# Score passes as pairs of 64-row matmuls, and a causal mask moved from TensorE to GpSimd, in a transformer layer

## The chip, the cores and the metric

One NeuronCore of a Trainium2 chip runs the kernel. The metric is the device time of one execution in microseconds (us), as a median over runs; lower is better. TensorE does the matmuls, VectorE, ScalarE and GpSimd (POOL in the profile) work on what it leaves in the eight PSUM banks, and DMA queues move data to and from memory.

## The reference

Four batches of 256 tokens, width 512, 32 query heads and 8 key/value heads of size 16. Causal attention, a residual and a layer norm, then a quantised feed-forward part with a second residual and layer norm:

```
q, k, v = x@Wq+bq, x@Wk+bk, x@Wv+bv            # 32 query heads, 8 key/value heads, 16 wide
scores  = q @ k.T / sqrt(16); later keys are masked with -inf
o       = softmax(scores) @ v;  x = layernorm(x + o@Wo + bo)
inter   = silu(x/128 @ w_gate.T) * (x/128 @ w_up.T)     # 1376 wide
q8      = trunc(clip(inter*128)); out = trunc(clip(q8 @ w_down.T * 128))
x       = layernorm(x + out)
```

## The kernel before

All matmuls that must be exact are made of hi and lo parts. For attention the parts are stacked: a query head is 64 rows of `QT` (hi, hi, lo, and 16 rows that carry the row maximum), a key head 64 rows of `KT`. Two query heads lie in one 128-row column block of `QT`: an even head in rows 0 to 63, an odd one in rows 64 to 127. `KT` has two copies of each key head: copy 0 fills rows 0 to 63 and copy 1 rows 64 to 127, and the other half of each copy is zero.

The attention loop has 32 steps, one for each batch and key/value head (four query heads). Its pieces run in a software pipeline, and the code writes their order out by hand, engine by engine. In loop step i TensorE does:

- `scores0(i)`: scores of the first 128 queries, in bank 0, on top of a mask that is itself a matmul (`identity_bf` times `later_keys`);
- `scores1(i)`: scores of the second 128 queries, banks 1 and 2, one 512-column matmul each (two heads by 256 keys), and a 256-column mask matmul behind each;
- every fourth step `transpose_maxima`: VectorE has reduced the scores to row maxima (`maxima0`, `maxima1`); they are turned, split in hi and lo by VectorE (`split_maxima`) and sent by SP with four DMAs into the spare rows of `QT`;
- `scores_t(i - LAG2)`: the scores again, transposed (keys on partitions) and less their maximum: banks 3 and 4 hold the first 128 keys with all 256 queries for the even heads and for the odd ones, bank 5 the last 128 keys with the last 128 queries; each has a mask matmul (`early_queries`). ScalarE takes the exponentials into `probs` (`probabilities`, three instructions);
- `pv(i - LAGV)`: probabilities times values, in four 32-column tiles of the array, bank 6; ScalarE copies it out (`copy_o`);
- `transpose_o(i - LAGT)`: turned back in bank 7, and normalised by VectorE (`normalise_o`).

LAG2, LAGV, LAGT are 6, 7 and 8. Between steps lie the projections of later batches (`qkv_behind`), the transposes of their stacks (`stacks_behind`) and, from step 33 on, the output projection (`project_behind`). ScalarE issues the loads of `w_o` and of `x` at step 22. GpSimd makes the constants at the start and later the lo parts of stacks and weights. After the loop comes the feed-forward part, which the change doesn't touch. All matmuls go through one helper, `mm`, so they share one line.

## Time and profile before

| | us |
|---|---|
| median of 3 runs | 378.83 (378.73 to 379.14) |
| profiled execution, first to last instruction (span) | 376.8 |
| TensorE busy | 362.8 |
| VectorE busy | 221.3 |
| ScalarE busy | 173.1 |
| GpSimd busy | 87.4 |

The profile is of one execution. Of that execution the span is known, and no time beside it; the median of the runs lies 2.0 us above the span, which is what surrounds the instructions. Busy times are sums over the whole span and say nothing of a single stage. A matmul's row has a start and a modelled duration; matmuls overlap in it, so how long one keeps the array is read from start to start.

### The profile page before, as it was taken

What the parts mean: (1) busy time and instruction counts of PE and PEld (TensorE: products, weight loads), DVE (VectorE), ACT (ScalarE), POOL (GpSimd) and SP (SyncE); (2) the same over time, 40 slices, a digit from 0 to 9 for tenths busy, and PEclk for the clock granted to TensorE, in tenths of its full rate; (3) what the DMA queues carried; (4) which work ended last, traced back from release to release, by engine and by line L of the source; (5) the groups of instructions that cost most, each with busy time, mean ns of one, the idle gap of its engine ahead of it and who ended that gap; (6) DMA issues with size and microseconds to landing.
All of it is one profiled execution on the core that took longest, in us unless ns stands there. A gap on an engine that the chain in (4) does not pass through costs nothing.

```text
span 376.8 us, 6131 instructions
## 1 busy us (share of the span) xinstructions
PE 362.8 (96%) x2267; PEld 281.0 (75%) x2288; DVE 221.3 (59%) x462; ACT 173.1 (46%) x313; POOL 87.4 (23%) x74
## 2 busy tenths in 40 slices
PE   7998999999999999999999999999999999999993
PEld 4886866677766766667777788888888888888882
DVE  3778676777447685753558755434533543456666
ACT  5567435566345756693443443224343432223332
POOL 9715320000011001594000132244443223000000
PEclk9999999999999999999999999999999999999997
DMA  7500000000000095000000052222012200001012
GB/s 260 201 0 0 2 4 6 0 5 2 5 0 5 0 312 198 6 3 3 2 0 0 2 169 86 83 83 81 26 60 83 83 0 0 2 0 50 36 56 83
DMA packets 8921, 18.82 MB, mean 50 GB/s; under 512 B 960, under 2 KB 2240, under 8 KB 8896
## 3 DMA queue, kind: packets, MB, share of 16 engines
q1 hardware_dynamic: 7328, 15.34, 11.7%
q10 hardware_dynamic: 1568, 3.15, 2.5%
q8 instruction: 16, 0.26, 0.3%
q14 instruction: 9, 0.07, 0.1%
HBM read 16.12 MB, written 2.10 MB: 48 GB/s over the span
## 4 chain that ended last, share of the span: by engine, by line
PE 90%; DVE 4%; DMA 2%; ACT 1%; issue 1%; SPq 1%; DVEq 0%
PE bank L385 80%; PE bank L434 5%; PE bank L523 3%; DMA wqkv_raw<-w_qkv 1%; DMA QT<-max_rows 1%; PE bank L542 1%; PE bank L568 1%; DVE qkv_rows L903 1%; SPq L271 1%; PE bank L479 0%; DVE stats L1091 0%; DVE y L1089 0%; DVE neg_max L925 0%; DVE mag L1037 0%; DVE q_int L1086 0%
## 5 line engine op out<-in xcount | busy, mean ns | idle before, releaser
L385 PE MATMUL bank<-x1T_hi,gate_up_hi 128*128 128x512 f32 x176 | 68.7, 390 | 0.6 <-issue 0.6
L385 PE MATMUL bank<-x1T_hi,gate_up_lo 128*128 128x512 f32 x176 | 68.5, 389 | 0.0
L385 PE MATMUL bank<-x1T_lo,gate_up_hi 128*128 128x512 f32 x176 | 68.5, 389 | 0.0
L751 ACT ACTIVATE probs<-bank 128x512 f32<-128x512 f32 x96 | 50.4, 598 | 38.7 <-PE bank L385 38.6
L1048 DVE TENSOR_TENSOR val<-silu_g,bank 128x512 f32<-128x512 f32 x22 | 15.1, 687 | 60.1 <-PE bank L385 58.1
L385 PE MATMUL bank<-QT,KT 128*128 128x256 f32 (+1 forms) x128 | 44.4, 419 | 0.5 <-DMA QT<-max_rows 0.5
L933 DVE TENSOR_REDUCE neg_max<-bank 128x2 f32<-128x512 f32 x64 | 40.9, 678 | 2.3 <-PE bank L385 2.3
L364 POOL TENSOR_TENSOR gate_up_lo<-gate_up_raw,gate_up_hi 128x1024 fp32r<-128x1024 f32 x11 | 27.2, 2482 | 63.2 <-ACT gate_up_hi L762 63.2
L833 ACT ACTIVATE sign<-val 128x512 bf16<-128x512 f32 x22 | 13.9, 631 | 60.2 <-DVE val L1048 60.2
L385 PE MATMUL bank<-KT,QT 128*128 128x512 f32 (+1 forms) x128 | 39.6, 409 | 1.3 <-DVE qkv_rows L903 1.3
L385 PEld LDWEIGHTS bank<-x1T_hi,gate_up_hi 128*128 128x128 f32 x176 | 33.0, 188 | 7.6 <-issue 1.0
L385 PEld LDWEIGHTS bank<-x1T_hi,gate_up_lo 128*128 128x128 f32 x176 | 33.1, 188 | 6.9
L385 PEld LDWEIGHTS bank<-x1T_lo,gate_up_hi 128*128 128x128 f32 x176 | 33.0, 188 | 6.8
L385 PE MATMUL bank<-w_down_hi,inter_q 128*128 128x512 f32 (+1 forms) x99 | 35.3, 365 | 0.0
L385 PE MATMUL bank<-w_down_lo,inter_q 128*128 128x512 f32 (+1 forms) x99 | 35.2, 365 | 0.0
L337 POOL TENSOR_TENSOR q_stack<-qkv_rows,q_stack 128x512 fp32r<-128x512 f32 x8 | 10.4, 1294 | 80.2 <-ACT q_stack L720 80.2
L385 PE MATMUL bank<-probs,v_ones 128*32 128x128 f32 (+1 forms) x512 | 27.4, 332 | 0.0
L950 DVE RECIPROCAL inv_sum<-bank 128x8 f32<-128x8 f32 x32 | 6.6, 207 | 33.8 <-PE bank L523 33.8
L385 PEld LDWEIGHTS bank<-QT,KT 128*128 128x128 f32 x128 | 24.8, 194 | 2.1 <-DMA QT<-max_rows 0.7
L385 PE MATMUL bank<-later_keys,identity_bf 128*128 128x256 bf16 (+1 forms) x78 | 23.4, 301 | 1.6 <-DVE neg_max L925 1.6
L385 PEld LDWEIGHTS bank<-KT,QT 128*128 128x128 f32 x128 | 22.9, 192 | 2.4 <-DVE neg_max L933 0.7
L385 PE MATMUL bank<-early_queries,identity_bf 128*128 128x256 bf16 (+1 forms) x93 | 24.4, 313 | 0.0
(109 smaller groups left out, 641.6 us busy)
## 6 DMA issues: line engine op xcount, KB each, us to landing
gate_up_raw<-w_gate_up SPq DMA_DIRECT2D x11, 512.0 KB, 3.5
w_down_raw<-w_down SPq DMA_DIRECT2D x11, 256.0 KB, 3.8
x<-x_tok ACTq DMA_DIRECT2D x1, 2048.0 KB, 12.5
out<-y SPq DMA_DIRECT2D x8, 256.0 KB, 2.0
wqkv_raw<-w_qkv SPq DMA_DIRECT2D x4, 384.0 KB, 5.0
xT_raw<-xT SPq DMA_DIRECT2D x1, 1024.0 KB, 4.9
wo_raw<-w_o ACTq DMA_DIRECT2D x1, 1024.0 KB, 5.2
xT_raw<-xT SPq DMA_DIRECT2D x4, 128.0 KB, 5.1
```

The lines of the kernel that those rows point to most:

```text
L271: sp.dma_start(QT[row:row + 1, 2 * g0:2 * g0 + UH // 2, cols].bitcast(F32), max_rows[j:UH:2, u % 2, r, :].bitcast(F32)).then_inc(max_in, 16)
L337: nc.gpsimd.tensor_tensor(q_stack[:, par, :, 2 * HD:EXTRA].bitcast(F32R), q, q_stack[:, par, :, 0:HD], ALU.subtract).then_inc(q_lo, 1)
L364: nc.gpsimd.tensor_tensor(gul[:, slot], gu_raw[:, slot], guh[:, slot].bitcast(F32), ALU.subtract).then_inc(gu_lo, 1)
L385: return nc.tensor.matmul(out, lhsT, rhs, start=start, stop=stop, skip_group_check=shared)
L434: last = nc.tensor.transpose(bank[ring(tt)[j % 3]][:, k * P:(k + 1) * P], src, identity[:, :])
L523: last = nc.tensor.transpose(bank[7][:, qt * P:(qt + 1) * P], o_cols[:, s % 2, qt * P:(qt + 1) * P], identity[:, :])
L542: last = nc.tensor.transpose(bank[ot_bank(tt)][:, c * P:(c + 1) * P], o_tok[:, tt, c * P:(c + 1) * P], identity[:, :])
L751: nc.scalar.activation(dst, src, ACT.Exp, scale=SCALE).then_inc(exp_done, 1)
L833: nc.scalar.activation(sign[:, k % 2, :], val[:, k % 2, :], ACT.Sign).then_inc(sign_done, 1)
L933: nc.vector.tensor_reduce(neg_max[:, u, 1, REP * v + 2 * a:REP * v + 2 * a + 2], bank[1 + a][:, :].rearrange("p (h k) -> p h k", h=2), AX. ...
L950: nc.vector.reciprocal(inv_sum[:, :, :], o[:, :, :, HD]).then_inc(sum_inv, 1)
L1048: nc.vector.tensor_tensor(val[:, k % 2, :], silu_g[:, k % 2, :], bank[2 * k + 1][:, :], ALU.mult).then_inc(val_done, 1)
```

## The change

The second-half scores (`scores1`) no longer multiply all 128 rows with a zero half. Each 512-column matmul becomes two of 256 columns, and each of these uses 64 rows: rows 0 to 63 of the array for the even head, into bank 1, and rows 64 to 127 for the odd head, into bank 2. The two 256-column masks stay, behind the four. Both banks are waited for together. VectorE writes the maxima with a stride of two, since a bank now holds heads of one parity.

The transposed scores of banks 3 and 4 (`scores_t`) become such a pair too, of 512 columns each. Their mask matmuls and bank 5's go. Bank 5's own matmuls stay on the full array. GpSimd sets the masked probabilities to zero after the exponentials, by one select per step over 1024 columns (`mask_probs`), and `pv` waits for it. `probs` gets a third buffer, LAGV and LAGT grow by one, the GpSimd work on `w_o` and `x` is spread over the steps from 26 and from 30 on, and two weight casts on ScalarE (`GU_AT`) move from steps 30 and 31 to 38 and 39. The tile `early_queries` goes.

```diff
--- before.py
+++ after.py
@@ -58,7 +58,7 @@
     EXTRA = 3 * HD
-    LAG2, LAGV, LAGT = 6, 7, 8
+    LAG2, LAGV, LAGT = 6, 8, 9
     SCALE = float(HD) ** -0.5
@@ -107,12 +106,12 @@
                 v_ones = sb("v_ones", [P, TT, KV, 2 * HD], F32)
-
-                probs = sb("probs", [P, 2, 3, REP, P], F32)
+                o_cols = sb("o_cols", [P, 2, T], F32)
+                inv_sum = sb("inv_sum", [P, 2, REP], F32)
+
+                probs = sb("probs", [P, 3, 3, REP, P], F32)
                 neg_max = sb("neg_max", [P, 2, 2, UH], F32)
                 max_rows = sb("max_rows", [UH, 2, 2, T], F32R)
-                o_cols = sb("o_cols", [P, 2, T], F32)
-                inv_sum = sb("inv_sum", [P, 2, REP], F32)
                 w_raw = sb("wqkv_raw", [P, C, QKV], F32)
@@ -204,7 +203,8 @@
-        GU_AT = range(STEPS - 2, STEPS)
+        GU_AT = range(STEPS + LAG2, STEPS + LAG2 + 2)
+        BO_AT = STEPS - 2
         WO_AT = range(STEPS - 2 - C, STEPS - 2)
@@ -341,21 +338,38 @@
-            for tt in range(TT):
-                stack_lo(tt)
-                if tt == TTH - 1:
-                    for c in range(C):
-                        pool.wait_ge(x_hi, C + 1 + c + 1)
-                        nc.gpsimd.tensor_tensor(xl[:, c, :], x_raw[:, c, :], xh[:, c, :].bitcast(F32),
-                                                ALU.subtract).then_inc(x2_lo, 1)
-            for c in range(C):
+            def mask_probs(e):
+                pool.wait_ge(exp_done, 3 * (e + 1))
+                diagonal = probs[:, e % 3, 0:2].rearrange("p k h q -> p (k h) q")
+                nc.gpsimd.affine_select(out=diagonal, in_=diagonal, compare_op=ALU.is_ge, fill=0.0, base=0,
+                                        pattern=[[0, 2 * REP], [1, P]], channel_multiplier=-1).then_inc(masked, 1)
+
+            def wo_lo_part(c):
                 pool.wait_ge(wo_hi, c + 1)
...
                                         ALU.subtract).then_inc(wo_lo, 1)
-            pool.wait_ge(x1_in, 16)
-            pool.wait_ge(bias_in, 32)
-            for tt in range(TT):
+
+            def x_plus_bo(tt):
+                if tt == 0:
+                    pool.wait_ge(x1_in, 16)
+                    pool.wait_ge(bias_in, 32)
                 nc.gpsimd.tensor_tensor(x1[:, tt, :], x1[:, tt, :], bo_rows[:, :], ALU.add).then_inc(x_bo, 1)
+
+            for tt in range(TTH):
+                stack_lo(tt)
+            for c in range(C):
+                pool.wait_ge(x_hi, C + 1 + c + 1)
+                nc.gpsimd.tensor_tensor(xl[:, c, :], x_raw[:, c, :], xh[:, c, :].bitcast(F32),
+                                        ALU.subtract).then_inc(x2_lo, 1)
+            for i in range(STEPS + LAG2):
+                if i >= LAG2:
+                    mask_probs(i - LAG2)
+                if i in qkv_behind:
+                    stack_lo(qkv_behind[i])
+                if i in WO_AT:
+                    wo_lo_part(i - WO_AT[0])
+                if 0 <= i - BO_AT < TT:
+                    x_plus_bo(i - BO_AT)
@@ -460,12 +474,15 @@
                     wait_copied(stacks_behind[s - 1], 3)
                     wait_copied(stacks_behind[s - 1])
+                if s:
+                    pe.wait_ge(max1, 2 * s)
                 for c in range(2):
-                    if s:
-                        pe.wait_ge(max1, 2 * s - 1 + c)
-                    mm(bank[1 + c][:, :], QT[:, 2 * g + c, bh * T + P:bh * T + T], KT[:, :, g, bh * T:bh * T + T],
-                       True, False, True)
-                    mm(bank[1 + c][:, :].rearrange("p (h k) -> p h k", h=2)[:, :, P:T], identity_bf[:, :],
+                    for a in range(2):
+                        rows = slice(a * W4, (a + 1) * W4)
+                        mm(bank[1 + a][:, c * T:(c + 1) * T], QT[rows, 2 * g + c, bh * T + P:bh * T + T],
+                           KT[rows, a, g, bh * T:bh * T + T], c == 0, False, True)
+                for a in range(2):
+                    mm(bank[1 + a][:, :].rearrange("p (h k) -> p h k", h=2)[:, :, P:T], identity_bf[:, :],
                        later_keys[:, 0:2, :], False, True, True).then_inc(s1_done, 1)
@@ -484,31 +501,29 @@
                 pe.wait_ge(max_in, 64 * (s // UNIT + 1))
                 q = QT[:, 2 * g:2 * g + 2, bh * T:bh * T + T]
+                if s:
+                    pe.wait_ge(exp_done, 3 * (s - 1) + 2)
+                else:
+                    pe.wait_ge(kv_biased, 6)
                 for a in range(2):
-                    if s:
-                        pe.wait_ge(exp_done, 3 * (s - 1) + a + 1)
-                    elif a == 0:
-                        pe.wait_ge(kv_biased, 6)
-                    mm(bank[3 + a][:, :], KT[:, a, g, bh * T:bh * T + P], q, True, False, True)
-                    mm(bank[3 + a][:, :].rearrange("p (h c q) -> p h c q", h=2, c=2)[:, :, 0, :], identity_bf[:, :],
-                       early_queries[:, 0:2, :], False, True, True).then_inc(st_done, 1)
+                    rows = slice(a * W4, (a + 1) * W4)
+                    mm(bank[3 + a][:, :], KT[rows, a, g, bh * T:bh * T + P], q[rows], True, True, True).then_inc(st_done, 1)
                 if s:
                     pe.wait_ge(exp_done, 3 * s)
-                mm(bank[5][:, :], identity_bf[:, :], early_queries[:, :, :].rearrange("p h q -> p (h q)"), True, False, True)
                 for a in range(2):
-                    last = mm(bank[5][:, a * T:(a + 1) * T], KT[:, a, g, bh * T + P:bh * T + T], q[:, :, P:T], False, a == 1, True)
+                    last = mm(bank[5][:, a * T:(a + 1) * T], KT[:, a, g, bh * T + P:bh * T + T], q[:, :, P:T], a == 0, a == 1, True)
                 last.then_inc(st_done, 1)
 
...
 
                 b, g, bh = at(s)
-                pe.wait_ge(exp_done, 3 * (s + 1))
+                pe.wait_ge(masked, s + 1)
                 if s:
                     pe.wait_ge(o_out, s)
                 for j in range(REP):
-                    mm(bank[6][32 * j:32 * j + 32, 0:T], v_ones[:, 2 * b, g, :], probs[:, s % 2, 0:3:2, j, :], True, False, True)
+                    mm(bank[6][32 * j:32 * j + 32, 0:T], v_ones[:, 2 * b, g, :], probs[:, s % 3, 0:3:2, j, :], True, False, True)
                 for j in range(REP):
-                    last = mm(bank[6][32 * j:32 * j + 32, P:T], v_ones[:, 2 * b + 1, g, :], probs[:, s % 2, 1, j, :],
+                    last = mm(bank[6][32 * j:32 * j + 32, P:T], v_ones[:, 2 * b + 1, g, :], probs[:, s % 3, 1, j, :],
                               False, True, True)
                 last.then_inc(pv_done, 1)
@@ -737,11 +752,11 @@
             def probabilities(e):
-                p = probs[:, e % 2]
+                p = probs[:, e % 3]
                 for a in range(3):
                     act.wait_ge(st_done, 3 * e + a + 1)
-                    if a == 0 and e >= 2:
-                        act.wait_ge(pv_done, e - 1)
+                    if a == 0 and e >= 3:
+                        act.wait_ge(pv_done, e - 2)
                     if a < 2:
@@ -930,7 +945,7 @@
                     dve.wait_ge(s1_done, 2 * s + a + 1)
-                    nc.vector.tensor_reduce(neg_max[:, u, 1, REP * v + 2 * a:REP * v + 2 * a + 2],
+                    nc.vector.tensor_reduce(neg_max[:, u, 1, REP * v + a:REP * (v + 1):2],
                                             bank[1 + a][:, :].rearrange("p (h k) -> p h k", h=2),
...
```

What this makes of a steady step on TensorE. In the rows bank0 is `scores0`, bank1 and bank2 are `scores1`, bank3 to bank5 are `scores_t`; `KT` or `QT` named first is what moves through the array. Before:

```order
L385 MATMUL bank0<-later_keys,identity_bf 128x512
L385 MATMUL bank0<-KT,QT 128x256 x2
L385 MATMUL bank1<-KT,QT 128x512
L385 MATMUL bank1<-later_keys,identity_bf 128x2x128
L385 MATMUL bank2<-KT,QT 128x512
L385 MATMUL bank2<-later_keys,identity_bf 128x2x128
L385 MATMUL bank3<-QT,KT 128x512
L385 MATMUL bank3<-early_queries,identity_bf 128x2x128
L385 MATMUL bank4<-QT,KT 128x512
L385 MATMUL bank4<-early_queries,identity_bf 128x2x128
L385 MATMUL bank5<-early_queries,identity_bf 128x512
L385 MATMUL bank5<-QT,KT 128x256 x2
```

Now:

```order
L399 MATMUL bank0<-later_keys,identity_bf 128x512
L399 MATMUL bank0<-KT,QT 128x256 x2
L399 MATMUL bank1<-KT,QT 128x256
L399 MATMUL bank2<-KT,QT 128x256
L399 MATMUL bank1<-KT,QT 128x256
L399 MATMUL bank2<-KT,QT 128x256
L399 MATMUL bank1<-later_keys,identity_bf 128x2x128
L399 MATMUL bank2<-later_keys,identity_bf 128x2x128
L399 MATMUL bank3<-QT,KT 128x512
L399 MATMUL bank4<-QT,KT 128x512
L399 MATMUL bank5<-QT,KT 128x256 x2
```

Three mask matmuls are gone, the two 512-column matmuls of banks 1 and 2 are four of 256 columns that alternate between the banks, and banks 3 and 4 follow each other directly.

On GpSimd, from the last stack parts to the feed-forward part. `x<-x,bo_rows` adds the output bias to the residual, `wo_lo` is the lo part of `w_o`. Before:

```order
L337 TENSOR_TENSOR q_stack<-qkv_rows,q_stack 128x32x16
L341 TENSOR_TENSOR k_stack<-qkv_rows,k_stack 128x8x16
L353 TENSOR_TENSOR wo_lo<-wo_raw,wo_hi 128x512 x4
L358 TENSOR_TENSOR x<-x,bo_rows 128x512 x8
L364 TENSOR_TENSOR gate_up_lo<-gate_up_raw,gate_up_hi 128x1024 x2
L369 TENSOR_TENSOR w_down_lo<-w_down_raw,w_down_hi 128x512 x2
```

Now, the first of the rows from the middle of the loop and the others from steps 26 to 31:

```order
L344 AFFINE_SELECT probs<-probs 128x1024 x8
L349 TENSOR_TENSOR wo_lo<-wo_raw,wo_hi 128x512
L344 AFFINE_SELECT probs<-probs 128x1024
L349 TENSOR_TENSOR wo_lo<-wo_raw,wo_hi 128x512
L344 AFFINE_SELECT probs<-probs 128x1024
L349 TENSOR_TENSOR wo_lo<-wo_raw,wo_hi 128x512
L344 AFFINE_SELECT probs<-probs 128x1024
L349 TENSOR_TENSOR wo_lo<-wo_raw,wo_hi 128x512
L344 AFFINE_SELECT probs<-probs 128x1024
L356 TENSOR_TENSOR x<-x,bo_rows 128x512
L344 AFFINE_SELECT probs<-probs 128x1024
L356 TENSOR_TENSOR x<-x,bo_rows 128x512
```

A select of 1024 columns stands in front of each piece that ran in one go before.

At the end of the loop on TensorE, behind the last projection but two (`bank2<-wo_hi,oT_lo` ends it). Before:

```order
L385 MATMUL bank2<-wo_hi,oT_lo 128x512
L568 MATMUL bank3<-identity,x1 128x128 x4
L523 MATMUL bank7<-identity,o_cols 128x128 x2
L568 MATMUL bank4<-identity,x1 128x128 x4
L542 MATMUL bank0<-identity,o_tok 128x128 x4
```

Now:

```order
L399 MATMUL bank2<-wo_hi,oT_lo 128x512
L399 MATMUL bank6<-probs,v_ones 32x256 x4
L399 MATMUL bank6<-probs,v_ones 32x128 x4
L538 MATMUL bank7<-identity,o_cols 128x128 x2
L583 MATMUL bank3<-identity,x1 128x128 x4
L538 MATMUL bank7<-identity,o_cols 128x128 x2
L583 MATMUL bank4<-identity,x1 128x128 x4
L557 MATMUL bank0<-identity,o_tok 128x128 x4
L557 MATMUL bank7<-identity,o_tok 128x128 x4
```

The last value pass (bank 6) and the transposes before the last stand behind that projection now.

## Rows read from the trace of the kernel before

**Rows 1.** The page: span, busy time by engine, DMA issues.

```profile
span 376.8 us, 6131 instructions
PE 362.8 (96%) x2267; PEld 281.0 (75%) x2288; DVE 221.3 (59%) x462; ACT 173.1 (46%) x313; POOL 87.4 (23%) x74
...
out<-y SPq DMA_DIRECT2D x8, 256.0 KB, 2.0
```

**Rows 2.** Stretch and length, each engine's busy time, granted clock, DMA share, GB/s.

```profile
58.25:78.73 20.48, 20.48 (x190) 13.44 (x192) 15.12 (x32) 11.30 (x23) 0.00 (x0) 1.00 0.02 5
```

**Rows 3.** The chain in order of time: start us, us, what.

```profile
61.41 3.12 PE bank L385 x30
...
64.90 3.12 PE bank L385 x29
...
139.41 4.51 DMA QT<-max_rows
```

**Rows 4.** A steady step, TensorE and weight loads (PEld): start us, us, what.

```profile
65.42 0.09 PEld L385 LDWEIGHTS bank<-later_keys,identity_bf 128*128 128x128 bf16 x1 [0.16 <-issue]
...
65.78 0.10 PEld L385 LDWEIGHTS bank<-later_keys,identity_bf 128*128 128x128 bf16 x1
...
66.63 0.38 PE L385 MATMUL bank<-early_queries,identity_bf 128*128 128x512 bf16 x1
...
66.96 0.28 PE L385 MATMUL bank<-QT,KT 128*128 128x256 f32 x1
```

**Rows 5.** Matmuls of a projection back to back, 256 and 512 columns.

```profile
100.35 0.28 PE L385 MATMUL bank<-wqkv_hi,xT_lo 128*128 128x256 f32 x1
100.47 0.40 PE L385 MATMUL bank<-wqkv_hi,xT_hi 128*128 128x512 f32 x1
100.70 0.39 PE L385 MATMUL bank<-wqkv_lo,xT_hi 128*128 128x512 f32 x1
```

**Rows 6.** The value pass's 32-column tiles and what follows, groups of four.

```profile
67.17 0.42 PE L385 MATMUL bank<-probs,v_ones 128*32 128x256 f32 x4
67.41 0.40 PE L385 MATMUL bank<-probs,v_ones 128*32 128x256 f32 x4
67.62 0.40 PE L385 MATMUL bank<-probs,v_ones 128*32 128x128 f32 x8
67.73 0.29 PE L385 MATMUL bank<-probs,v_ones 128*32 128x128 f32 x4
67.96 0.33 PE L523 MATMUL bank<-identity,o_cols 128*128 128x128 f32 x1
68.12 0.27 PE L523 MATMUL bank<-identity,o_cols 128*128 128x128 f32 x1
68.23 0.38 PE L385 MATMUL bank<-later_keys,identity_bf 128*128 128x512 bf16 x1
```

**Rows 7.** VectorE in that step; in brackets idle time before and its end.

```profile
64.94 0.21 DVE L950 RECIPROCAL inv_sum<-bank 128x8 f32<-128x8 f32 x1 [1.16 <-PE bank L523]
```

**Rows 8.** Selects on GpSimd by time, and its widest pass by line.

```profile
2.73 0.29 POOL L314 TENSOR_SCALAR_AFFINE_SELECT identity<-identity 128x128 f32<-128x128 f32 x1 [0.24 <-POOL early_queries L311]
...
3.22 0.63 POOL L317 TENSOR_SCALAR_AFFINE_SELECT later_keys<-later_keys 128x512 bf16<-128x512 bf16 x1
...
L364 POOL TENSOR_TENSOR gate_up_lo<-gate_up_raw,gate_up_hi 128x1024 fp32r<-128x1024 f32 x11 | 27.2, 2482 | 63.2 <-ACT gate_up_hi L762 63.2
```

**Rows 9.** ScalarE's load of x; VectorE and SP on maxima, by time.

```profile
131.77 0.52 ACTq L793 DMA_DIRECT2D x<-x_tok  x1
...
136.48 0.41 DVE L941 CAST max_rows<-bank 16x256 fp32r<-16x256 f32 x1 [0.16 <-PE bank L479]
...
137.37 2.67 SPq L271 DMA_DIRECT2D QT<-max_rows  x4
```

**Rows 10.** Who waited for whom: us in total, times, longest.

```profile
PEld bank L385 <- DVE neg_max L933: 0.7, 4, 0.2
...
PE bank L385 <- DMA QT<-max_rows: 0.5, 1, 0.5
```

More of the change, by code:

```diff
@@ L80, in layer @@
         later_keys = keep("later_keys", [P, REP, P], BF16)
-        early_queries = keep("early_queries", [P, REP, P], BF16)
         bo_rows = keep("bo_rows", [P, D], F32)
@@ L164, in layer @@
         max_t, max_hi, max_lo = sem("max_t"), sem("max_hi"), sem("max_lo")
-        st_done, exp_done, pv_done = sem("st_done"), sem("exp_done"), sem("pv_done")
+        st_done, exp_done, masked, pv_done = sem("st_done"), sem("exp_done"), sem("masked"), sem("pv_done")
         o_out, o_t, sum_inv, o_norm = sem("o_out"), sem("o_t"), sem("sum_inv"), sem("o_norm")
@@ L310, in _ @@
             nc.gpsimd.memset(later_keys[:, :, :], 0.0).then_inc(zeroed, 1)
-            nc.gpsimd.memset(early_queries[:, :, :], 0.0).then_inc(zeroed, 1)
-            pool.wait_ge(zeroed, 4)
+            pool.wait_ge(zeroed, 3)
             for m in (identity, identity_bf):
@@ L315, in _ @@
                                         pattern=[[-1, P]], channel_multiplier=1).then_inc(consts, 1)
-            for m, sign_of_key in ((later_keys, -1), (early_queries, 1)):
-                nc.gpsimd.affine_select(out=m[:, :, :], in_=m[:, :, :], compare_op=ALU.is_ge, fill=MASKED, base=0,
-                                        pattern=[[0, REP], [sign_of_key, P]],
-                                        channel_multiplier=-sign_of_key).then_inc(consts, 1)
+            nc.gpsimd.affine_select(out=later_keys[:, :, :], in_=later_keys[:, :, :], compare_op=ALU.is_ge, fill=MASKED,
+                                    base=0, pattern=[[0, REP], [-1, P]], channel_multiplier=1).then_inc(consts, 1)
             nc.gpsimd.memset(q_stack[:, :, :, EXTRA:W4], 0.0).then_inc(consts, 1)
@@ L325, in _ @@
             nc.gpsimd.memset(v_ones[:, :, :, HD:2 * HD], 1.0).then_inc(consts, 1)
+            pool.wait_ge(consts, 8)
+            nc.gpsimd.memset(KT[W4:P, 0, :, :].bitcast(F32), 0.0).then_inc(consts, 1)
             pool.wait_ge(consts, 9)
-            nc.gpsimd.memset(KT[W4:P, 0, :, :].bitcast(F32), 0.0).then_inc(consts, 1)
+            nc.gpsimd.memset(KT[0:W4, 1, :, :].bitcast(F32), 0.0).then_inc(consts, 1)
             pool.wait_ge(consts, 10)
-            nc.gpsimd.memset(KT[0:W4, 1, :, :].bitcast(F32), 0.0).then_inc(consts, 1)
-            pool.wait_ge(consts, 11)
             def stack_lo(tt):
@@ L577, in _ @@
             qkv(2)
-            pe.wait_ge(consts, 11)
+            pe.wait_ge(consts, 10)
             pe.wait_ge(q_biased, 1)
@@ L716, in stack_hi @@
                 else:
-                    act.wait_ge(consts, 11)
+                    act.wait_ge(consts, 10)
                 act.wait_ge(q_biased, tt + 1)
@@ L914, in copy_stacks @@
                 if tt == 0:
-                    dve.wait_ge(consts, 11)
+                    dve.wait_ge(consts, 10)
                 for j in copied_by(tt)[1]:
```

## The prediction

> **What bounds the kernel now.** I read the page first, then the busy time by stage, the chain that ended last, and then one step of the attention loop instruction by instruction. The page shows TensorE busy for 362.8 of 376.8 us [rows 1]. In the steady part of attention, 58.25 to 78.73 us, TensorE is busy all of the time, VectorE 15.1 of 20.5 us, ScalarE 11.3, GpSimd not at all, and the granted clock is 1.00, the 2.4 GHz level [rows 2]. The chain runs through TensorE alone here: one step lasts from 61.41 to 64.90, that is 3.49 us [rows 3]. VectorE stands idle 1.16 us of a step waiting for TensorE [rows 7], so its own work is 2.33 us; ScalarE's, by its share in rows 2, is 11.3 / 20.5 x 3.49 = 1.9 us. So what TensorE saves per step comes off the time, down to the point where VectorE or a DMA takes over.
>
> **What is taken off TensorE in a step.** First the prices. A 256-column matmul is followed by the next after 0.12 us (100.35 to 100.47), a 512-column one after 0.23 (100.47 to 100.70) [rows 5]. A 512-column matmul with its 256-column mask matmul comes round every 0.36 us (weight loads for the masks at 65.42 and 65.78) [rows 4], so a mask matmul costs 0.13. The 512-column mask of bank 5 starts at 66.63 and the second score matmul behind it at 66.96; less one 256-column matmul this is 0.21 [rows 4].
> Before: second-half scores 2 x 0.36 = 0.72; transposed scores 2 x 0.36 + 0.21 = 0.93 (bank 5's own scores stay). Together 1.65 us.
> After, if the two halves of a pair run at once: four 256-column matmuls as two pairs 2 x 0.12 = 0.24, the two masks that stay 0.13 + 0.12, the transposed pair 0.23. Together 0.72. That is 0.93 us less.
>
> **Do the halves run at once?** No row of before shows row halves. The nearest is the probability-times-value pass, whose four 32-column tiles work side by side: four matmuls of 256 columns form one group, and the next group of four starts 0.21 us later (67.41 to 67.62) [rows 6], although four in turn would take 4 x 0.12 by rows 5 at the least. Bounds: nothing saved by pairing (0.24 + 0.23 = 0.47 us a step dearer) and all of it. I take all, since each half of a pair writes its own bank, as the code has it, and the nearest row shows full overlap.
>
> **What switching the array costs.** This is the term that decides. Around the 32-column tiles the trace shows a gap each way [rows 4, 6]. Entering: bank 5's last 256-column matmul starts at 66.96 and should give way at 67.08, the tiles start at 67.17 (0.09), and their first group takes 0.24 against 0.21 for the second (0.03). Leaving: the last group starts at 67.73 and the transposes at 67.96, 0.23 where the group before took 0.11 (0.12), and the first transpose takes 0.16 against 0.11 for the second (0.05). One visit to another tiling costs 0.29 us. The change adds two visits a step: pairs of 64 rows stand between full-array matmuls in the second-half scores and again in the transposed scores. Bounds for the two: nothing, and 0.58. I take 0.58, because the nearest row is just such a switch.
> The Trainium skill (TensorEngine Tiling (Array Packing), Key Properties) says that a change of tiling mode, not of the tile alone, drains the engine. The trace agrees for the 32-column tiles, with the gaps of 0.09 and 0.12 us above; by that rule the sum stays as I make it, and without it the rival "free switches" below holds.
>
> So a step goes from 3.49 to 3.49 - 0.93 + 0.58 = 3.14 us. Split by place: the second-half scores get 0.06 dearer (0.24 + 0.25 + 0.29 against 0.72), the transposed scores 0.41 cheaper. There are 32 steps; the steps with projections or stack transposes keep the same TensorE pieces. 32 x 0.35 = **11.2 us**.
>
> **The select on GpSimd.** A select of 128 columns takes 0.29 us, of 512 columns 0.63 [rows 8]; the slope gives 1.08 us for 1024 columns. The first of these is f32 and the second bf16, so the slope mixes two types; as the dear end I take the two-input pass over 1024 f32 columns, 2.48 [rows 8]. I take 1.08, since it is the same instruction. It lies beside TensorE: GpSimd was idle in the steady part [rows 2], and the value pass now comes two steps after the exponentials, over 6 us. In the later steps GpSimd also has a pass over 512 columns per step, about half of 2.48; 1.08 + 1.24 = 2.3 us is below 3.14. Cost nothing; without this cover, see the rival.
>
> **Waits that move.** The second-half scores now wait for both reductions of the step before, not bank by bank. In steady steps VectorE needs 2.33 of 3.14 us, so both are long done. Every fourth step it also splits the maxima, which takes from 136.48 to 137.37, 0.89 us [rows 9]; 2.33 + 0.89 = 3.22 against 3.14 and the two transposes of that step (0.22 at the 0.11 of rows 6), just hidden. In the first six steps, where there is little other work, TensorE already waits for these reductions four times, 0.7 us in all [rows 10]; waiting for both there costs about as much as half of that again: **0.3 us**. The transposed scores wait for two exponentials of the step before; ScalarE has 1.2 us a step to spare.
> At step 26 the transposed scores wait for the row maxima, which SP sends behind the 2 MB load of x that ScalarE issued at 131.77. They land 4.51 us after 139.41 [rows 3], and TensorE stands still for it, 0.5 us [rows 10]. This time is set by the DMA; TensorE's work between the issue and there shrinks by three transposed scores at 0.41 less four times 0.06, so the stall grows by **1.0 us**. In the other units split and sends take 0.89 + 2.67 us [rows 9], and a landing some 2 us (the stores' median, [rows 1]), 5.6 us together; the use comes two steps later, over 6 us: hidden.
> The lag of the value pass and of the output transposes grows by one step, so the last value pass goes behind the last projection but two. It is the same work in another place; what it exposes of copy and wait I put at **0.1 us**. The two weight casts that leave steps 30 and 31 on ScalarE go to steps 38 and 39, where it has no exponentials. The mask tile no longer made at the start was off the chain.
>
> **Sum.** 11.2 - 1.0 - 0.3 - 0.1 = 9.8 us. The profiled span 376.8 becomes 367.0. The median of the runs is 378.8, 2.0 us more than that span, for what lies around it; I keep these 2.0: **369.0 us**. By itself, with a switch visit of 0.19 to 0.39 us instead of 0.29 (64 visits, 6.4 us either way), the forecast reaches from 363 to 375.
>
> **Rivals.**
> Free switches: halves are entered without a gap. Then a step saves 0.93. For it: the gaps in rows 6 are of column tiles, not row halves. Against it: nothing shows an entry without one. 32 x 0.93 = 29.8; less 3.0 at the DMA of step 26 (three times 0.70 and four times 0.23), less 3.0 because in six of the four-step units VectorE's 3.22 plus some 0.1 of handover exceeds the 2.56 + 0.22 of TensorE by 0.5, less 1.3 in the first six steps, where VectorE would set the pace, less 0.4: 22.1. That gives **356.7 us**, chance 0.17.
> Pairs in turn: the halves don't overlap, and the visits cost 0.29. The change then doesn't do what it says. 0.93 - 0.47 - 0.58 = -0.12 a step, 3.8 us lost: **382.6 us**, slower. It decides as soon as pairing brings less than 0.12 of its 0.47. For it: no row shows row halves side by side; against it, the tiles of rows 6. Chance 0.12.
> Weight loads bind: each pair needs two loads of 128 columns. A 256-column matmul with a load of its own follows in 0.12 [rows 5], so a load takes at most that, and two in turn make a 256-column pair take 0.24. The second-half scores lose 0.24 a step, a 512-column pair loses nothing: 0.11 a step, 3.5 - 0.3 - 0.4 = 2.8: **376.0 us**, chance 0.13.
> The Trainium skill (TensorE: Matmul & The Clock Gate, LDWEIGHTS (loading the stationary operand)) gives such a load 128 columns at 1.2 GHz, 0.107 us whatever the rows. By it, an estimate, this rival would come to about 375; no run yet shows two such loads one behind the other without a matmul between.
> GpSimd binds: the select takes 2.48. In steps 26 to 31 GpSimd then needs 3.7 against 3.14 a step, 3.5 us late after six, of which about 2 are slack; some 1.5 us lost: **370.5 us**, chance 0.10.
>
> **How the numbers follow.** The forecast has 0.48, the rivals 0.17, 0.12, 0.13 and 0.10. Within 0.2% (0.76 us) is about what this measurement can't tell from no change. Faster by more: forecast, free switches, GpSimd, and most of the loads case, less something for waits that I don't see: 0.82. Slower: pairs in turn, and a little of the others: 0.14. Same: 0.04. The range reaches from 357 to 377: it leaves out pairs in turn and half of the free switches, 2 in 10.
>
> **What would show it.** Each pair as two starts a few ns apart, with one matmul's time to the next pair; gaps of 0.1 us or more into and out of pairs; steady steps 3.1 us apart; a select of 1.1 us per step; TensorE's wait at step 26 near 1.5 us. It is wrong if a pair takes twice a matmul, if the gaps are absent, or if VectorE has no idle time left.

## The result, and the profile after

The changed kernel takes 374.69 us (median of four, 373.84 to 375.62) against 378.99 (378.73 to 379.40): ratio 0.9886, 95% interval 0.9865 to 0.9907. It is 4.3 us faster, where 9.8 were forecast. The profiled execution took 375.29 us; its page, span and busy time [rows 1]:

```profile
span 373.6 us, 6117 instructions
PE 355.3 (95%) x2256; PEld 270.3 (72%) x2256; DVE 223.8 (60%) x462; ACT 171.0 (46%) x313; POOL 121.3 (32%) x104
```

TensorE is busy 7.5 us less, the span is only 3.2 us shorter: 4.3 us of what TensorE saved came back as waiting. So two questions: why it saved less than planned, and which waits are new.

A steady step on TensorE, over time (start us, us, what) [rows 3, 4]; the last five lines are closer views of the same step, with the weight loads (PEld) of two places. A bracket gives the idle time of that engine just before and what ended it; `issue` means nothing that the profile shows:

```profile
63.06 0.38 PE L399 MATMUL bank<-later_keys,identity_bf 128*128 128x512 bf16 x1
64.04 0.39 PE L399 MATMUL bank<-later_keys,identity_bf 128*128 128x256 bf16 x2
65.23 0.86 PE L399 MATMUL bank<-probs,v_ones 128*32 128x256 f32 x16
66.29 0.38 PE L399 MATMUL bank<-later_keys,identity_bf 128*128 128x512 bf16 x1
...
63.60 0.50 PE L399 MATMUL bank<-KT,QT 64*128 64x256 f32 x4
64.36 0.50 PE L399 MATMUL bank<-QT,KT 64*128 64x512 f32 x2
64.80 0.51 PE L399 MATMUL bank<-QT,KT 128*128 128x256 f32 x2
...
63.60 0.30 PEld L399 LDWEIGHTS bank<-KT,QT 64*128 64x128 f32 x4
...
64.80 0.30 PEld L399 LDWEIGHTS bank<-QT,KT 128*128 128x128 f32 x2 [0.25 <-issue]
```

The step lasts 3.23 us (63.06 to 66.29), not 3.14. The halves do run at once: the two 512-column matmuls of a pair are through in 0.50 us, where two in turn need 0.23 + 0.39 = 0.62 by rows 5, and the four of 256 columns in 0.50 instead of 3 x 0.12 + 0.28 = 0.64. These ends are modelled; the kernel with one visit, below, shows the same from start to start. But bank 5's two 256-column matmuls take 0.51 from the first's start to the second's end, and 0.12 + 0.28 = 0.40 would do [rows 5]: their record begins at 64.80 together with their weight load, which no matmul covers.

The new waits, over time on VectorE, GpSimd and TensorE: scores1 waits for a stack transposition's copies into KT, and at the end of attention the transposes of x wait for VectorE's normalisations [rows 7]:

```profile
79.37 0.69 DVE L246 CAST KT<-bank 64x512 fp32r<-64x512 f32 x1
80.32 0.39 PE L399 MATMUL bank<-KT,QT 64*128 64x256 f32 x2 [0.30 <-DVE KT L246]
86.61 0.50 PE L399 MATMUL bank<-KT,QT 64*128 64x256 f32 x4 [0.30 <-DVE KT L246]
...
195.16 2.35 POOL L378 TENSOR_TENSOR gate_up_lo<-gate_up_raw,gate_up_hi 128x1024 fp32r<-128x1024 f32 x1 [1.53 <-ACT gate_up_hi L777]
195.68 2.58 DVE L994 TENSOR_SCALAR x<-x,mean_var,rstd 128x512 f32<-128x512 f32 x2
197.86 1.12 PE L583 MATMUL bank<-identity,x 128*128 128x128 f32 x8 [0.89 <-DVE x L994]
```

Who waited for whom at step 26 [rows 10], and the window behind it (its third number from the end is the granted clock) [rows 2]:

```profile
PE bank L399 <- DMA QT<-max_rows: 1.4, 1, 1.4
```

```profile
140.40:144.60 4.20, 4.20 (x29) 2.56 (x29) 0.89 (x3) 2.46 (x5) 1.95 (x2) 0.59 0.50 190
```

At step 26 TensorE stood still for 1.4 us (0.5 before), and then ran 4.2 us at a granted clock of 0.59, mostly at its 1.2 GHz level; the step from maxima 26 to 27 lasts 6.0 us (138.21 to 144.21). Of the four executions two are near 375.4 and two near 374.0; this clock fall is in the profiled one, which is of the first kind.

### The profile page after: what moved, and what is told of

It is laid out like the page before. It is cut to its first block, busy times and chain, and to the rows that moved or that the text cites. A ratio compares the mean times of both kernels' runs of the same rounds, so it can differ in the third digit from the quotient of the medians.

```text
span 373.6 us, 6117 instructions
## 1 busy us (share of the span) xinstructions
PE 355.3 (95%) x2256; PEld 270.3 (72%) x2256; DVE 223.8 (60%) x462; ACT 171.0 (46%) x313; POOL 121.3 (32%) x104
## 4 chain that ended last, share of the span: by engine, by line
PE 87%; DVE 7%; DMA 2%; ACT 1%; issue 1%; SPq 1%; DVEq 0%
PE bank L399 77%; PE bank L448 5%; PE bank L538 3%; DMA QT<-max_rows 1%; DVE neg_max L948 1%; DVE KT L246 1%; PE bank L583 1%; DVE KT L245 1%; DMA wqkv_raw<-w_qkv 1%; PE bank L557 1%; DVE qkv_rows L918 1%; DVE x L994 1%; SPq L271 1%; PE bank L496 0%; DVE stats L1106 0%
## 5 line engine op out<-in xcount | busy, mean ns | idle before, releaser
L344 POOL TENSOR_SCALAR_AFFINE_SELECT probs<-probs 128x1024 f32<-128x1024 f32 x32 | 34.9, 1092 | 70.8 <-ACT probs L766 70.6
L399 PE MATMUL bank<-KT,QT 64*128 64x256 f32 (+1 forms) x192 | 33.7, 348 | 2.3 <-DVE KT L246 1.2
L399 PE MATMUL bank<-QT,KT 128*128 128x256 f32 (+1 forms) x128 | 29.9, 415 | 1.4 <-DMA QT<-max_rows 1.4
L399 PEld LDWEIGHTS bank<-KT,QT 64*128 64x128 f32 (+1 forms) x192 | 22.4, 191 | 8.2 <-ACT KT L246 1.9
L399 PE MATMUL bank<-later_keys,identity_bf 128*128 128x256 bf16 (+1 forms) x96 | 25.0, 315 | 2.7 <-DVE neg_max L940 1.5
L399 PEld LDWEIGHTS bank<-QT,KT 128*128 128x128 f32 (+1 forms) x128 | 15.5, 186 | 16.1 <-issue 13.4
L399 PE MATMUL bank<-wqkv_hi,xT_hi 128*128 128x512 f32 x64 | 22.2, 346 | 1.2 <-DVE xT_lo L902 1.0
```

Source lines behind the costliest of these rows:

```text
L344: nc.gpsimd.affine_select(out=diagonal, in_=diagonal, compare_op=ALU.is_ge, fill=0.0, base=0, pattern=[[0, 2 * REP], [1, P]], channel_mult ...
L399: return nc.tensor.matmul(out, lhsT, rhs, start=start, stop=stop, skip_group_check=shared)
```

## The experiments

To compare steps without the stall and the clock falls I use the 18 steps between the reduction of the first-half maxima of step 8 and that of step 26 (neg_max, 128x4, on VectorE). Two such rows, of the changed kernel:

```profile
57.35 0.69 DVE L940 TENSOR_REDUCE neg_max<-bank 128x4 f32<-128x512 f32 x1 [0.22 <-PE bank L399]
...
138.21 0.69 DVE L940 TENSOR_REDUCE neg_max<-bank 128x4 f32<-128x512 f32 x1
```

| kernel | 18 steps, us | time, us | ratio to before |
|---|---|---|---|
| before | 84.50 | 378.99 | |
| changed | 80.86 | 374.69 | 0.9886 |
| select only | 77.73 | 368.55 | 0.9741 [0.9709, 0.9772] |
| pairs only | 85.88 | 382.26 | 1.0086 [1.0069, 1.0103] |
| changed + zero matmul | 81.03 | 374.70 | 0.9884 [0.9867, 0.9900] |
| bank 5 first | 77.98 | 372.41 | 0.9838 [0.9807, 0.9869] |
| one visit | 78.98 | 371.30 | 0.9820 [0.9777, 0.9862] |
| masks first | 82.58 | 375.73 | 0.9919 [0.9900, 0.9939] |
| value pass ahead | 83.30 | 377.35 | 0.9953 [0.9926, 0.9979] |

### The two halves of the change apart

Select only, against the changed kernel (the waits and the column order of `maxima1` are as before, too):

```diff
 scores1
-                for c in range(2):
-                    for a in range(2):
-                        mm(bank[1 + a][:, c * T:(c + 1) * T], QT[rows, 2 * g + c, ...], KT[rows, a, g, ...], c == 0, False, True)
+                for c in range(2):
+                    mm(bank[1 + c][:, :], QT[:, 2 * g + c, ...], KT[:, :, g, ...], True, False, True)
 scores_t
-                    mm(bank[3 + a][:, :], KT[rows, a, g, ...], q[rows], True, True, True).then_inc(st_done, 1)
+                    mm(bank[3 + a][:, :], KT[:, a, g, ...], q, True, True, True).then_inc(st_done, 1)
...
```

> Only the select on GpSimd stays; scores1 and scores_t are full-array matmuls again (scores_t without mask matmuls). Theory (the pairs cost more in visits to the other tiling than they save, the whole gain is the select's): the steady step is 3.49 less the masks' 0.47, about 3.02 us against 3.24 with the pairs, and the kernel takes 366 to 369 us, 6 to 8 under the changed one. Rival (the visits are cheap, and the gain is missing because GpSimd's select disturbs the other engines): the step stays at 3.2 us or more and the time at 374 or above.

Pairs only, against the kernel before:

```diff
 scores1
-                    mm(bank[1 + c][:, :], QT[:, 2 * g + c, ...], KT[:, :, g, ...], True, False, True)
+                    for a in range(2):
+                        mm(bank[1 + a][:, c * T:(c + 1) * T], QT[rows, 2 * g + c, ...], KT[rows, a, g, ...], c == 0, False, True)
 scores_t
-                    mm(bank[3 + a][:, :], KT[:, a, g, ...], q, True, False, True)
+                    mm(bank[3 + a][:, :], KT[rows, a, g, ...], q[rows], True, False, True)
...
```

> The kernel before with only the pairs (the mask matmuls stay, GpSimd selects nothing). Theory (two visits cost 0.69 us a step, pairing saves 0.45): the steady step is 3.7 us and the kernel is slower than before by 6 to 8 us, about 386. By the forecast's own price of 0.58 for two visits it would be about 383; if the visits are free and the select is what disturbs, about 365 to 370.

Select only: 368.55 us (368.22 to 370.57). Pairs only: 382.26 (382.12 to 382.65), 3.3 slower than before, near the 383 that the forecast's own price of a visit gave and not the 386 of my theory. Select only came out as its theory had it. The steps, first of select only, then of pairs only:

```profile
61.74 0.38 PE L399 MATMUL bank<-later_keys,identity_bf 128*128 128x512 bf16 x1
...
64.77 0.38 PE L399 MATMUL bank<-later_keys,identity_bf 128*128 128x512 bf16 x1
```

```profile
66.48 0.38 PE L385 MATMUL bank<-later_keys,identity_bf 128*128 128x512 bf16 x1
67.46 0.39 PE L385 MATMUL bank<-later_keys,identity_bf 128*128 128x256 bf16 x2
...
68.98 0.86 PE L385 MATMUL bank<-probs,v_ones 128*32 128x256 f32 x16
70.05 0.38 PE L385 MATMUL bank<-later_keys,identity_bf 128*128 128x512 bf16 x1
```

The select alone takes 0.46 us off the step (3.49 to 3.03), the pairs alone add 0.08 (3.57). Both should give 3.11; they give 3.23. The 0.12 belongs to neither part: it appears only when both are there. By the times the select gains 10.4 us, and the pairs on top of it lose 6.1. The place of the 0.12: from the second-half mask to the value pass, pairs only needs 1.52 us (67.46 to 68.98) with 0.47 of masks that the select makes needless, so 1.05 were due, and the changed kernel needs 1.19 (64.04 to 65.23).

### What stands open behind the pair

A matmul of zeros was put there, which adds nothing to bank 5:

```diff
+                mm(bank[5][:, 0:T], zeros[:, 0:P], zeros[:, 0:T], True, False, True)
                 for a in range(2):
-                    last = mm(bank[5][:, a * T:(a + 1) * T], ..., a == 0, a == 1, True)
+                    last = mm(bank[5][:, a * T:(a + 1) * T], ..., False, a == 1, True)
```

> The changed kernel with a needless matmul of zeros in bf16 (256 columns into bank 5) between the pair of banks 3 and 4 and the two float32 matmuls of bank 5, that is 32 matmuls more of 0.12 us each by the projection's rows. Theory (behind the pair the float32 weight load of bank 5 stands open for some 0.1 us; the mask matmul that the change took away had covered it): the added matmul lies over that load, the steady step stays at 3.22 to 3.27 us and the time within 1 us of the changed kernel's. Rival (nothing stands open there): the step grows by 0.12, to 3.36 us, and the time by 3.8 us.

374.70 us (374.26 to 375.27): 32 needless matmuls cost nothing that the time shows, and 0.17 us in the 18 steps, 0.01 each where 0.12 was their price. So some 0.1 us had stood open there. In the step:

```profile
64.53 0.51 PE L399 MATMUL bank<-QT,KT 64*128 64x512 f32 x2
64.97 0.28 PE L399 MATMUL bank<-zeros 128*128 128x256 bf16 x1
65.01 0.48 PE L399 MATMUL bank<-QT,KT 128*128 128x256 f32 x2
65.42 0.86 PE L399 MATMUL bank<-probs,v_ones 128*32 128x256 f32 x16
```

Pair to value pass: 0.89 us with it, 0.87 without (64.36 to 65.23). The other way out is to put bank 5 ahead of the pair:

```diff
 scores_t
+                for a in range(2):
+                    last = mm(bank[5][:, a * T:(a + 1) * T], ..., a == 0, a == 1, True)
+                last.then_inc(st_done, 1)
...
                 for a in range(2):
                     mm(bank[3 + a][:, :], KT[rows, a, g, ...], q[rows], True, True, True).then_inc(st_done, 1)
-                for a in range(2):
-                    last = mm(bank[5][:, a * T:(a + 1) * T], ..., a == 0, a == 1, True)
-                last.then_inc(st_done, 1)
...
 probabilities
-                for a in range(3):
+                for n, a in enumerate((2, 0, 1)):
...
```

> The changed kernel, but in scores_t the two full-array matmuls of bank 5 stand ahead of the pair of banks 3 and 4, so that the pair goes over straight into the value product (ScalarE takes bank 5 first as well). Still two visits, but one drain fewer, and no load of bank 5's weights stands open behind a pair. Theory (what the two edits cost together and neither alone is the float32 weight load behind the visit): of the 1.07 us from the second mask matmul to the value product some 0.3 go, the steady step falls from 3.24 to 2.92 to 2.98 us, the time to about 367 to 369. Rival (a visit has one price wherever it stands): only the drain goes, 3.13 us a step, 372. Rival (the step is bound elsewhere): 3.23 us, no gain.

The 18 steps, between these two rows, fall from 80.86 to 77.98, nearly as low as with the select alone:

```profile
59.29 0.69 DVE L937 TENSOR_REDUCE neg_max<-bank 128x4 f32<-128x512 f32 x1
...
137.27 0.69 DVE L937 TENSOR_REDUCE neg_max<-bank 128x4 f32<-128x512 f32 x1
```

Ordinary steps last 2.9 to 3.1 us, about as the theory had it (step 9 takes 3.24, where scores1 waits 0.14 for a reduction; every fourth takes 3.32). The time misses the 367 to 369: it is 372.41 (370.96 to 373.94). In this kernel's profiled execution the clock was granted at half in the first steps, where the changed kernel's shows 1.00, and the step between maxima 2 and 3 took 6.28 us there, not 4.70; the mean granted clock of its four executions is 0.981 to 0.992. The window is:

```profile
37.70:40.20 2.50, 2.50 (x14) 2.50 (x13) 0.76 (x2) 1.44 (x3) 2.29 (x2) 0.50 0.03 7
```

### Fewer visits

The pairs of scores1 and of scores_t next to each other, with the masks and bank 5 behind them (steps 14, 15, 18, 19, 22, 23 as they were: the edit reaches 20 steps, not the 22 that I wrote):

```diff
                     scores1(i)
+                    if LAG2 <= i and not behind:
+                        scores_t(i - LAG2)
+                    masks1(i)
...
-                    scores_t(i - LAG2)
...
+                    third_t(i - LAG2)
...
```

> The changed kernel with the pairs of scores1 and of scores_t next to each other in 22 steps, so that a step has one visit to the other tiling and not two. Theory (a visit costs about 0.3 us: a drain of 0.09 each way and a weight load of 0.11 that nothing covers): the steady step falls from 3.24 to about 2.95 us and the time by 5 to 7 us, to 368 to 370. Rival (the step is bound by something else, the select or a wait on a reduction): the time stays within 1.5 us of 374.7.

371.30 us (370.98 to 374.16), 3.4 less than the changed kernel and not the 5 to 7 expected. Rows of its steps:

```profile
66.51 0.38 PE L399 MATMUL bank<-later_keys,identity_bf 128*128 128x512 bf16 x1
67.39 0.40 PE L399 MATMUL bank<-QT,KT 64*128 64x512 f32 x2
67.73 0.39 PE L399 MATMUL bank<-later_keys,identity_bf 128*128 128x256 bf16 x2
...
69.35 0.38 PE L399 MATMUL bank<-later_keys,identity_bf 128*128 128x512 bf16 x1
...
72.00 1.27 DVE L960 TENSOR_REDUCE neg_max<-bank 128x2 f32<-128x512 f32 x2
73.33 0.50 PE L399 MATMUL bank<-KT,QT 64*128 64x256 f32 x4 [0.29 <-DVE neg_max L960]
```

An ordinary step is down to 2.84 us (66.51 to 69.35), 0.39 less for one visit. A pair that follows a pair gives way after 0.34 (67.39 to 67.73); the same pair as the first of its visit needs 0.44 (64.36 to 64.80 above). Two in turn would need 0.46 from start to start, so the halves do run at once. The 0.10 between the two goes to a weight load that doesn't come early at the entry, and 0.34 less 0.23 leaves 0.11 at the exit; with 0.08 at the entry (64.04 plus two masks of 0.12 to 64.36 in the changed kernel) a visit costs 0.29. The other 0.1 of the 0.39 is the load of bank 5, which the second-half masks now cover. But every fourth step now waits: VectorE splits the maxima first, the later masks make its second-half reductions late (72.00), and scores1 waits for them at 73.33. That step lasts 3.56 us, and much of the gain is lost there.

The next edit puts all full-array work ahead of one visit (second-half masks started first, bank 5, then all pairs, then the value pass) and, in the steps behind a stack transposition, the value pass ahead of scores1:

```diff
+                        if i >= LAGV:
+                            pv(i - LAGV)
                     scores1(i)
+                    if LAG2 <= i and not behind:
+                        scores_t(i - LAG2)
+                    pairs1(i)
+                    if LAG2 <= i and not behind:
+                        pairs_t(i - LAG2)
...
```

> The changed kernel with all full-array work of a step (scores0, the mask matmuls of scores1, bank 5 of scores_t) ahead of one single visit for all three pairs, which goes over into the value product; in the steps behind a stack transposition the value product stands ahead of scores1. Theory (visits and open weight loads were the loss): the steady step falls to 2.65 to 2.8 us without the late steps of the kernel with one visit (3.56 us at every fourth step, where scores1 waited for a reduction), the time to 362 to 366. Rival (a step this short is bound by VectorE's reductions or the chain of score, exponential and select): steps stay at 2.9 us or more, 367 or above.

375.73 us (375.56 to 376.87): three ordinary steps of the 18 last 2.65 to 2.81 us, as in the theory, but every fourth 3.77, and the steps behind transpositions got longer. By the time the rival holds: in the 18 steps TensorE waits nine times, 4.7 us in all, for VectorE's second-half reductions, where the changed kernel waits once, 0.2.

### The copies into KT

In the six steps behind a stack transposition (14, 15, 22, 23) or a projection (18, 19) the value pass goes between scores_t and scores1, to cover the copies:

```diff
                         scores_t(i - LAG2)
+                        if i >= LAGV:
+                            pv(i - LAGV)
                     scores1(i)
...
-                if LAGV <= i < STEPS + LAGV:
+                if LAGV <= i < STEPS + LAGV and not behind:
                     pv(i - LAGV)
```

> The changed kernel, but in the steps that follow a stack transposition (14, 15, 18, 19, 22, 23) the value product of the step stands between scores_t and scores1 instead of behind scores1. Theory (scores_t alone has become too short to cover the copies into KT for which scores1 waits): the steps that begin with maxima 14 and 22 fall from 6.30 to about 5.9 us, and together with step 18 the time falls by 0.8 to 1.2 us. Rival (the copies end later than the value product too, or scores0 of the next step waits instead): these steps stay at 6.2 to 6.3 us.

377.35 us (375.99 to 380.81), 2.7 slower than the changed kernel. The wait for KT is gone, but another took its place, on the stack transposes behind (VectorE, then TensorE):

```profile
84.85 1.29 DVE L950 TENSOR_REDUCE neg_max<-bank 128x2 f32<-128x512 f32 x2 [0.71 <-PE bank L399]
86.23 0.30 PE L448 MATMUL bank<-identity,q_stack 128*128 128x128 f32 x1 [1.10 <-issue]
```

The transposes may only start when the step's reductions are done (they end at 86.14), and it was the value pass behind scores1 that had covered this. My theory was right about the wait, wrong about the remedy: one cover can't lie at two places.

### The stall and the end of attention

x loaded three steps later; and GpSimd's first two gate-up parts only behind the fourth normalisation:

```diff
                     if stacks_behind[i] == TT - 1:
                         act.dma_start(wo_raw[:, :, :], ...).then_inc(wo_in, 16)
-                        act.dma_start(x1[:, :, :], ...).then_inc(x1_in, 16)
+                if i == 25:
+                    act.dma_start(x1[:, :, :], ...).then_inc(x1_in, 16)
```

> The changed kernel with the 2 MB load of x issued by ScalarE at the end of step 25 instead of step 22. Theory (that load holds up the small transfer of the maxima for step 26, and the clock falls in the wait behind it): the step from maxima 26 to 27, 6.0 us in the changed kernel's profile, falls to about 3.3 us without a stretch at a granted clock of 0.5 there, and the time falls by 1.3 to 2.8 us, to 372 to 373.4. Rival (the maxima's transfer is held up by the loads on its own queue, not by x): that step stays at 5 to 6 us.

```diff
+            pool.wait_ge(x1_done, TTH)
             for split_lo in (gate_up_lo, down_lo):
```

> The changed kernel, but GpSimd begins its two low parts of the gate-up weights only when VectorE has normalised the first four row tiles. Theory (these GpSimd operations hold up VectorE's normalisations, for which TensorE's transposes wait): the normalisations take 0.5 to 0.6 us again, the wait of 0.9 us is gone and the time falls by about 1.3 us, with the fall seen behind 190 us of the span. Rival (the normalisations are late for another reason, or what GpSimd holds up next costs as much): the stretch behind 190 us is as long as it was.

With x later the stall is gone, maxima 26 to 27 now 3.23 us apart:

```profile
139.70 0.69 DVE L941 TENSOR_REDUCE neg_max<-bank 128x4 f32<-128x512 f32 x1
...
142.93 0.69 DVE L941 TENSOR_REDUCE neg_max<-bank 128x4 f32<-128x512 f32 x1
```

The time is 374.03 (372.62 to 374.36), 0.7 less where 1.3 to 2.8 were expected; the profiled execution again has a stretch at half clock in the first steps, which makes the step between maxima 2 and 3 1.6 us longer. With the gate-up parts late, VectorE and GpSimd read:

```profile
197.81 0.99 DVE L995 TENSOR_SCALAR x<-x,mean_var,rstd 128x512 f32<-128x512 f32 x2
...
198.88 4.75 POOL L378 TENSOR_TENSOR gate_up_lo<-gate_up_raw,gate_up_hi 128x1024 fp32r<-128x1024 f32 x2 [8.49 <-DVE x L995]
```

Two normalisations take 0.99 and not 2.58, and TensorE's wait of 0.89 is gone: from the last maxima to the end of the span this kernel needs 215.2 us, the changed one 216.0. The time alone, 374.54 (373.38 to 376.54), doesn't show it: its scatter is larger than the 0.9. It shows where the two edits are put together, first on the select alone, then on the changed kernel:

> The select alone (all matmuls of the scores on the full array), x loaded at the end of step 25, and GpSimd's gate-up low parts behind the fourth normalisation. Theory (the three losses are apart from each other): the kernel with the select alone, less its stall at step 26 (5.03 to about 3.0 us) and about 0.9 us of the tail: 365 to 366.5 us in the median. Rival (the stall only moves to the next maxima, step 30, or the tail's wait to another operation): 367.5 to 368.5.

> The changed kernel, pairs and all, with x loaded at the end of step 25 and GpSimd's gate-up parts behind the fourth normalisation. Against the same kernel without the pairs (365.67 us) it gives the pairs' price with the two other losses gone. Theory (the pairs cost about 0.2 us a step, and the stall and the tail are losses of their own): no stall at step 26, the normalisations at 0.5 us, 370 to 371.5 us. Rival (the pairs cost little and the stall and the tail were most of the loss): 366 to 368 us.

On the select alone: 365.67 us (365.47 to 366.55), 2.9 under the select alone, ratio 0.9651 [0.9634, 0.9667]: step 26 falls from 5.03 to 3.0 us, the normalisations to 0.5, as expected. On the changed kernel: 373.09 (371.38 to 374.68), ratio 0.985 [0.982, 0.988], above what was expected; its profiled execution, at 371.38 the fastest, has a span of 369.7 against 363.7 without pairs. So the pairs cost 6 us of span (7.4 by the medians), and the stall and the late normalisations were losses of their own.

Last, the one pair that might pay, put on top of the kernel at 365.67: banks 3 and 4 as a pair behind bank 5, over into the value pass (the bank 5 edit above, with scores1 on the full array):

> As the select alone with x later and the gate-up parts later, and one pair a step: banks 3 and 4 as a pair behind bank 5, so that the pair goes over straight into the value product and no load is left open; scores1 stays on the full array. Theory (pairing pays where a visit costs one extra drain of 0.1 us and covers its loads: 0.22 saved, 0.1 paid): the steady step is 2.88 to 2.93 us against 3.03 with the select alone, and the time 2 to 3.5 us under that of the same kernel without the pair, about 362 to 364. Rival (every visit costs more than one pair saves): the step is 3.05 us or longer and the time not under the other's.

365.34 us (365.26 to 365.75), ratio 0.9638 [0.9622, 0.9654]; 18 steps in 77.64 us against 77.69. Neither faster nor slower, and not the 2 to 3.5 us that were expected: ordinary steps are 0.02 to 0.07 us shorter and step 18 is 0.15 longer. Of the pair's 0.23, entry and first load alone take back 0.08 and 0.10. This version and the one at 365.67 beat both kernels.

## Why the prediction was half right

- **Pairs run at once; the select takes 1.1 us beside TensorE.** Right. The select's rows read 1.09 us and TensorE waits for none in the steady part:

```profile
66.54 1.09 POOL L344 TENSOR_SCALAR_AFFINE_SELECT probs<-probs 128x1024 f32<-128x1024 f32 x1 [2.14 <-ACT probs L766]
```

- **Prices, a visit 0.29.** Right in the sum, taken alone: the rows of the kernel with one visit give 0.08 + 0.10 + 0.11 = 0.29. That the sums agree is luck in part: the forecast, from 32-column tiles, had 0.12 going in and 0.17 going out, and no open load; the rows show 0.18 and 0.11. Masks 0.47 a step: select only shows 0.46. Pairs save 0.46 and pay 0.58, net 0.12 lost: pairs only shows 0.08 lost. Since a visit was worth more than a pair from the start, the whole gain was the select's, and my own numbers said so; I never wrote the two sums apart.
- **"3.49 - 0.93 + 0.58 = 3.14": the step that failed.** It added the parts as if independent. The mask matmuls between the pair and bank 5's own matmuls were also the cover of the weight load behind the visit; taken away, that load stands open. The step measured 3.23, and the zero matmul shows the 0.1 us that stood open. In 13 of the 18 steps this loses 0.9 us. That 374.69 lies within the forecast's 363 to 375 is luck: that range was for another price of a visit, and the sum of that price came out.
- **"32 x 0.35".** Applied to steps that don't have it. In the four of the 18 behind a stack transposition (14, 15, 22, 23) TensorE waits for the copies into KT, which the longer scores_t had covered: 0.02 us saved in sum instead of 1.4 (select only saves nothing there either). Step 18 saved nothing either (0.35). At its end stands a projection that waits for the step's reductions, before and after:

```profile
106.94 0.47 PE L385 MATMUL bank<-wqkv_hi,xT_hi 128*128 128x512 f32 x1
```

```profile
103.68 0.47 PE L399 MATMUL bank<-wqkv_hi,xT_hi 128*128 128x512 f32 x1 [0.21 <-DVE neg_max L948]
```

With both masks behind all four matmuls the second-half reductions begin later, and TensorE now waits 0.21 us for them. Pairs only has this wait too, select only hasn't. These five and the thirteen make up the 2.66 us between 18 x 0.35 = 6.3 and the 3.64 measured.
- **The stall, +1.0.** Right: it grew from 0.5 to 1.4. But the fall of the clock behind it was in no term: step 26 got 1.7 us longer, where 0.65 was forecast (1.0 less 0.35).
- **"Two weight casts ... where it has no exponentials".** ScalarE had room, but I left out the two GpSimd operations that follow them; they met VectorE's normalisations: 0.9 us of the end.
- **The rest.** The profiled span fell by 3.2 us, not by 9.8; beside the terms above (2.66, 1.05 and 0.9) some 2 us are left. Steps 27 to 30 lost 0.5 of it (0.9 saved in sum, not 1.4), and the last six scores_t 0.7 (0.29 saved in each, not 0.41). The remaining 0.8 I did not take apart.
- **The fill, 0.3.** Right in size: maxima 5 at 51.05 after 50.73. The row that it was taken from is of weight loads (PEld), not of matmuls, so the size is luck in part; in the changed kernel TensorE itself waits 0.57 us for these reductions in step 2.
- **The rivals.** Free switches and pairs in turn are excluded by the gaps and by the 0.34 us of a pair, the select at 2.48 us by its 1.09. Weight loads in turn came nearest with 376.0, but not by its mechanism: the four loads of scores1 lie side by side (63.60, 0.30 us in all, where four in turn would take 0.48 by the rival's 0.12). The estimate beside it, "about 375", is 374.3 when worked out as the rival is.
- **"A change of mode drains".** Shown, 0.08 and 0.11 us a side. The Trainium skill (TensorE: Matmul & The Clock Gate, Step-by-step: what each phase is for) says that weight loads are pulled ahead of running matmuls where the rows don't conflict or the spare weight buffer takes them. The trace agrees within one tiling (a pair behind a pair gives way in 0.34), and shows a limit: behind a change of tiling the first load came only with its matmul (64.80).

Open: why four profiles of kernels with paired scores1 (x later, gate-up later, bank 5 first, value pass ahead) had a stretch at half clock in the first steps, which the others had not. Nor is it shown why the clock fell behind the stall of 1.4 us in the changed kernel: select only stood still there for 1.7 us and then ran on at a granted clock of 1.00:

```profile
136.60:140.50 3.90, 3.90 (x33) 2.74 (x33) 1.72 (x5) 2.71 (x6) 1.73 (x2) 1.00 0.51 202
```

## What to carry to other kernels

Price an operation that you remove by what it covers as well as by its own length: a cheap matmul between two tilings can be free. Write the sum of each half of a double change by itself; here the half that cost time hid behind the one that brought it: the select alone, without the pairs, took 6.1 us less than both. A cover moved to a new wait leaves the old one bare, so look at both places before moving it.

## What the runs showed of the hardware

- A visit to 64-row halves costs 0.08 us at the entry, 0.10 for a float32 weight load that doesn't start early, and 0.11 at the exit; another 0.1 where, as with bank 5 here, two float32 matmuls of 256 columns follow it. 32 matmuls of zeros laid over that place cost 0.01 us each.
- Two of VectorE's normalisations of 128x512, from SBUF to SBUF, take 0.99 us alone and took 2.58 where GpSimd's subtraction ran (195.16 to 197.51). The Trainium skill (SBUF — State Buffer, SBUF: two separate sides) calls the port pair of the two an exclusive lock, held for a whole instruction. The trace agrees in the main: the first of the two, 0.54 us alone, began inside the subtraction (195.68), lasted 2.12 us and ended 0.29 us behind it. That is a little sooner than if it had done nothing before the subtraction's end.
